# Mixture of experts and channel attention on one core: the input x laid out by partition and loaded in three DMAs instead of four

## The chip, the cores and the metric

The kernel runs on one core of a Trainium2 chip. The metric is device time in microseconds (us) of one execution, as the median of several runs. The engines are TensorE (PE in the profile, its weight loads PEld), VectorE (DVE), ScalarE (ACT), GpSimd (POOL) and SyncE (SP), which here only issues DMAs. SBUF is the on-chip memory of 128 partitions, PSUM the memory that TensorE writes.

## The reference

x has shape (2, 256, 16, 16): two images, 256 channels, 256 positions. Two residual blocks follow each other:

```
x = x + moe(gn(x), gate_w, w1, w2, w3)        # 8 experts, the top 2 of each position
x = x + attention(gn(x), w_qkv, w_proj, b)    # channels attend to channels, 9 best kept
```

`gn` is a group normalization: 32 groups of 8 channels; mean and variance of a group go over its 8 channels and all 256 positions of one image. In `moe` each position's channel vector goes through a gated feed-forward of each expert, `(gelu(x w1) * (x w3)) w2`, and the outputs of its two best experts are added with softmax weights. Everything is in 32-bit floats.

## The kernel before

Channels lie on partitions. 256 channels are two blocks of 128, so x is held in `x_sb` as [128 partitions, 2 blocks t, 2 images b, 256 positions]. Nearly every product is made in three passes on TensorE with operands split into a high and a low part (`w_hi`, `w_lo`, `xn_hi`, `xn_lo`), and ScalarE, GpSimd and DVE make these parts. Each engine runs a program written out by hand, in one order, with semaphores between the engines.

**The start.** SP issues all loads from one queue, in order: four loads of x of 128 KB each (L246 to L248; image 0 block 0, image 0 block 1, image 1 block 0, image 1 block 1), each with a semaphore `x_in[q]` of its own; then the first 256 KB of expert 0's weights (L249, `w_first`), the gate's weights (L250), the rest of expert 0 (L251), experts 1 and 2 (L252, L253), the attention's weights (L254) and the bias (L255). In memory x is [image, channel, position], so one of the four loads reads 128 adjacent pieces of 1 KB, one for each partition.

**The first normalization.** DVE runs `stats_of` (L957, one BATCH_NORM_STATS2 for a 128x256 tile) for each of the four tiles q = 2b + t as it lands (L1029 to L1031). When all four are there, `norm_turned` (L978 to L1003) transposes the statistics, adds them up over groups and writes `neg_mean` (L995) and `variance` (L1003) for all four tiles at once. GpSimd makes `rstd` from the variance (L288). DVE centres the tiles of block 0 (L1008), ScalarE those of block 1 (`centre`, L436 to L441). In between, ScalarE makes the high part of expert 0's first weights (`ab_hi`, waits for `w_first`) and DVE their low part (`first_low`, L1036). Then `norm_hi` (L1015 on DVE, L450 on ScalarE) writes `xn_hi`, on which TensorE's first real product waits (`first_ab`, L690, L697). Until then TensorE runs 34 warm-up products on zeros (L642).

**The rest.** TensorE goes through the experts in a fixed order; weights of later experts are loaded into three buffers as the earlier ones are used up. After the last expert the sum x1 is normalized again and the attention follows, ending with four stores of 128 KB.

Of the kernel before, what the change touches and what calls it, by code (L numbers as in the profile page):

```python
# [28 lines left out]
P = 128  # L29
B, C, N = 2, 256, 256  # L30
T = B * N
CT = C // P
# [20 lines left out]


def build_program(nc, x, w_moe, w_gate, w_attn, bias, out, gate_rows):
    x_v = x.rearrange("b (t p) n -> p t b n", p=P)
    out_v = out.rearrange("b (t p) n -> p t b n", p=P)

    with ExitStack() as ctx:
        def sb(name, shape, dt=F32):  # L60
            return ctx.enter_context(nc.sbuf_tensor(name, shape, dt))

        def sem(name):
            return ctx.enter_context(nc.semaphore(name))


        x_sb = sb("x_sb", [P, CT, B, N])
# [102 lines left out]
        fin_bank = [[bank[6], bank[4]], bank[0:2]]  # L170


        x_in = [sem(f"x_in{q}") for q in range(B * CT)]
        gate_in, bias_in, wl_in = sem("gate_in"), sem("bias_in"), sem("wl_in")
        w_first = sem("w_first")
        w_in = [sem(f"w_in{s}") for s in range(3)]
# [66 lines left out]

        @block.sync
        def _(sp):
            for q in range(B * CT):  # L246
                b, t = q // CT, q % CT
                sp.dma_start(x_sb[:, t, b, :], x_v[:, t, b, :]).then_inc(x_in[q], 16)  # L248
            sp.dma_start(w_raw[:, 0, 0:WAB], w_moe[0:P, 0:WAB]).then_inc(w_first, 16)  # L249
            sp.dma_start(gate_sb[:], w_gate).then_inc(gate_in, 16)  # L250
            sp.dma_start(w_raw[:, 0, WAB:WE], w_moe[0:P, WAB:WE]).then_inc(w_in[0], 16)  # L251
            sp.dma_start(w_raw[:, 1, :], w_moe[P:2 * P, :]).then_inc(w_in[1], 16)  # L252
            sp.dma_start(w_raw[:, 2, :], w_moe[2 * P:3 * P, :]).then_inc(w_in[2], 16)  # L253
            sp.dma_start(wl_raw[:], w_attn).then_inc(wl_in, 16)  # L254
            sp.dma_start(bias_sb[:], bias).then_inc(bias_in, 16)  # L255

            def load(e, s):
                spent = FT if e == 4 else FT * (e - 1)
                sp.wait_ge(wy_hi, spent)
                sp.wait_ge(wy_lo, spent)  # L260
                sp.dma_start(w_raw[:, s, :], w_moe[bass.ds(e * P, P), :]).then_inc(w_in[s], 16)

            load(3, 1)
            sp.wait_ge(rows_ready, 1)
            sp.dma_start(gate_rows, combine_rows[:]).then_inc(rows_out, 16)
            sp.wait_ge(rows_out, 16)
            for k in range(1, E // 2):
                pair = slice(2 * k, 2 * k + 2)
                spread = gate_rows[pair, :].rearrange("(o e) t -> o e t", o=1).to_broadcast([P, 2, T])
                sp.dma_start(gates[:, 2 * k * T:2 * (k + 1) * T].rearrange("p (e t) -> p e t", e=2),  # L270
                             spread).then_inc(gates_in[k], 16)
            load(4, 0)
            load(5, 1)
            load(6, 0)

            sp.dma_start(w_raw[:, 2, :], w_moe[LAST * P:E * P, :]).then_inc(w_in[2], 16)
            for b in range(B):
                sp.wait_ge(res_ready, CT * b + 1)
                sp.dma_start(out_v[:, 0, b, :], res[:, CT * b, :]).then_inc(stored[0], 16)
            sp.wait_ge(stored[0], 16 * B)  # L280
# [151 lines left out]
        def _(act):  # L432
# [2 lines left out]

            def centre(b):  # L436
                q = CT * b + 1
                act.wait_ge(x_in[q], 16)
                act.wait_ge(mean_ready, 1)
                nc.scalar.activation(centred[:, 1, b, :], x_sb[:, 1, b, :], ACT.Identity,  # L440
                                     bias=neg_mean[:, 0, q:q + 1]).then_inc(centred_by_act, 1)  # L441
# [53 lines left out]
            act.wait_ge(ident_made, 1)  # L495
            copy(neg_ident[:], ident[:], scale=-1.0).then_inc(negated, 1)
            centre(0)
            act.wait_ge(w_first, 16)
            ab_hi(0, 0, 0, reused=False)
            centre(1)  # L500
            act.wait_ge(gate_in, 16)
            copy(gate_parts[:, :, 0, :], gate_sb[:].rearrange("p (t e) -> p t e", e=E)).then_inc(gate_hi_ready, 1)
# [436 lines left out]
        def _(dve):  # L939
# [16 lines left out]
            def stats_of(q, src):  # L956
                nc.vector.bn_stats(stats_by_col[:, :, :, q].rearrange("p e m -> p (e m)"), src).then_inc(stats_ready, 1)  # L957
# [68 lines left out]


            dve.wait_ge(moments_zeroed, 1)
            for q in range(B * CT):  # L1029
                dve.wait_ge(x_in[q], 16)  # L1030
                stats_of(q, x_sb[:, q % CT, q // CT, :])  # L1031
            norm_turned(0)
            for b in range(B):
                centre(x_sb, 0, b, 0)
# [273 lines left out]
```

## Time and profile before

| | |
|---|---|
| median of 3 runs | 103.25 us (103.21 to 103.44) |
| the profiled execution | 103.69 us, of which its span is 102.0 us |
| TensorE busy | 95.9 us, 94% of the span |
| DVE busy | 74.3 us, 73% |
| ScalarE busy | 54.0 us, 53% |
| GpSimd busy | 48.5 us, 48% |
| read and written in memory | 9.45 MB and 0.54 MB |

Times of rows count from the span's start. "SPq" is SP's queue of instructions that issue DMAs. The bracket at the end of a row of the timeline tells how long the engine was idle before it, and what ended that. A row of DMA issues gives the time from issue to the landing of the last byte.

### The profile page before, as it was taken

The page shows a single profiled execution, that of the slowest core. Times are in us where ns is not written, and L with a number is a line of the kernel's source. Part 1 is how long each engine was busy: PE and PEld are TensorE (multiplying, and loading weights), DVE is VectorE, ACT ScalarE, POOL GpSimd, SP SyncE. Part 2 cuts the span into 40 slices and gives each one's busy share as a digit, 9 for nine tenths or more (in the row PEclk, how much of TensorE's full clock was granted, in tenths as well). Part 3 has the DMA queues.
Part 4 walks back from the last instruction along what each step waited for, and adds up shares of the span by engine and source line. Part 5 has one row for each costly group of instructions (what it writes and reads, how often), then busy time and mean ns, then how long its engine had stood idle before and what let it go on. Part 6 is the DMA issues. An engine that isn't in the chain of part 4 may idle for free.

```text
span 102.0 us, 1731 instructions
## 1 busy us (share of the span) xinstructions
PE 95.9 (94%) x537; PEld 80.7 (79%) x537; DVE 74.3 (73%) x192; ACT 54.0 (53%) x119; POOL 48.5 (48%) x77
## 2 busy tenths in 40 slices
PE   5985999999999999999999999999999999999890
PEld 3765878778888888788888889899999788899770
DVE  1599458699769688758758455579487999998971
ACT  5139681546561755583483471834332955878430
POOL 6405695990236532733743734684222225468110
DMA  2799940064898003601950000000000000000033
GB/s 59 236 272 374 421 184 0 3 157 165 214 357 355 0 0 46 269 0 45 364 215 0 0 0 0 0 0 6 0 0 3 0 0 0 6 0 0 0 103 103
DMA packets 3336, 10.09 MB, mean 99 GB/s; under 512 B 632, under 2 KB 1656, under 8 KB 3200
## 3 DMA queue, kind: packets, MB, share of 16 engines
q1 hardware_dynamic: 3040, 9.73, 28.0%
q10 hardware_dynamic: 288, 0.26, 0.8%
q8 instruction: 4, 0.07, 0.3%
q14 instruction: 4, 0.03, 0.1%
HBM read 9.45 MB, written 0.54 MB: 98 GB/s over the span
## 4 chain that ended last, share of the span: by engine, by line
PE 84%; DVE 6%; DMA 3%; POOL 2%; issue 1%; ACT 1%; DVEq 0%; SPq 0%; POOLq 0%
PE bank L671 42%; PE bank L758 22%; PE bank L847 6%; PE bank L865 3%; PE bank L697 3%; DMA x_sb<-x 3%; PE bank L858 2%; PE bank L889 2%; PE bank L911 1%; POOL v_lo L291 1%; DVE stats_by_col L957 1%; PE bank L828 1%; PE bank L726 1%; DVE centred L1008 0%; DVE expo L1234 0%
## 5 line engine op out<-in xcount | busy, mean ns | idle before, releaser
L291 POOL TENSOR_TENSOR w_lo<-w_raw,w_hi 128x256 fp32r<-128x256 f32 (+1 forms) x31 | 31.8, 1049 | 27.6 <-ACT w_hi L433 24.4
L433 ACT ACTIVATE h_hi<-h 128x512 fp32r<-128x512 f32 (+1 forms) x18 | 10.5, 585 | 25.8 <-DVE h L1065 25.8
L671 PE MATMUL bank<-xn_lo,w_hi 128*128 128x512 f32 (+1 forms) x68 | 19.7, 371 | 0.0
L671 PE MATMUL bank<-xn_hi,w_lo 128*128 128x512 f32 (+1 forms) x68 | 19.6, 369 | 0.0
L671 PE MATMUL bank<-xn_hi,w_hi 128*128 128x512 f32 (+1 forms) x68 | 19.6, 369 | 0.0
L1056 DVE TENSOR_TENSOR ungated<-gelu,bank 128x512 f32<-128x512 f32 (+1 forms) x18 | 11.3, 627 | 9.4 <-ACT gelu L477 4.8
L1065 DVE TENSOR_TENSOR h<-ungated,gates 128x512 f32<-128x512 f32 (+1 forms) x18 | 15.5, 866 | 0.4
L954 DVE TENSOR_TENSOR h_lo<-h,h_hi 128x512 fp32r<-128x512 f32 (+1 forms) x16 | 10.5, 658 | 6.3 <-ACT h_hi L433 6.2
L433 ACT ACTIVATE w_hi<-w_raw 128x512 fp32r<-128x512 f32 (+1 forms) x32 | 14.9, 509 | 0.1
L671 PEld LDWEIGHTS bank<-xn_hi,w_lo 128*128 128x128 f32 x68 | 12.2, 188 | 2.5 <-POOL w_lo L291 0.2
L671 PEld LDWEIGHTS bank<-xn_hi,w_hi 128*128 128x128 f32 x68 | 12.2, 188 | 2.3
L671 PEld LDWEIGHTS bank<-xn_lo,w_hi 128*128 128x128 f32 x68 | 12.1, 188 | 2.2
L477 ACT ACTIVATE gelu<-bank 128x512 f32<-128x512 f32 (+1 forms) x18 | 9.7, 537 | 4.7 <-PE bank L671 4.3
L758 PE MATMUL bank<-h_hi,w_hi 128*128 128x256 f32 (+1 forms) x44 | 11.2, 336 | 0.0
L758 PE MATMUL bank<-h_lo,w_hi 128*128 128x256 f32 (+1 forms) x44 | 11.1, 333 | 0.0
L758 PE MATMUL bank<-h_hi,w_lo 128*128 128x256 f32 (+1 forms) x44 | 11.0, 331 | 0.0
L758 PEld LDWEIGHTS bank<-h_hi,w_hi 128*128 128x128 f32 x44 | 7.6, 189 | 1.1
L758 PEld LDWEIGHTS bank<-h_hi,w_lo 128*128 128x128 f32 x44 | 7.5, 189 | 0.9
L758 PEld LDWEIGHTS bank<-h_lo,w_hi 128*128 128x128 f32 x44 | 7.5, 189 | 0.8
L642 PE MATMUL bank<-still 128*128 128x256 bf16 x34 | 5.9, 357 | 1.2 <-DVE still L1024 1.2
L288 POOL TENSOR_TENSOR rstd<-variance,minus_half 128x2 f32<-128x2 f32 x4 | 2.9, 720 | 8.7 <-DVE variance L1003 6.1
L642 PEld LDWEIGHTS bank<-still 128*128 128x128 bf16 x34 | 4.3, 128 | 2.6 <-DVE still L1024 1.2
(156 smaller groups left out, 145.6 us busy)
## 6 DMA issues: line engine op xcount, KB each, us to landing
w_raw<-w_moe SPq DMA_DIRECT2D x7, 768.0 KB, 6.5
gates<-gate_rows SPq DMA_DIRECT2D x3, 512.0 KB, 5.0
wl_raw<-w_attn SPq DMA_DIRECT2D x1, 1024.0 KB, 10.0
x_sb<-x SPq DMA_DIRECT2D x4, 128.0 KB, 2.8
w_raw<-w_moe SPq DMA_DIRECT2D x1, 512.0 KB, 4.5
w_raw<-w_moe SPq DMA_DIRECT2D x1, 256.0 KB, 3.5
out<-expo SPq DMA_DIRECT2D x2, 128.0 KB, 1.7
out<-expo ACTq DMA_DIRECT2D x2, 128.0 KB, 1.7
```

What stands on the lines that cost most here:

```text
L291: nc.gpsimd.tensor_tensor(out_, whole, hi.bitcast(F32), ALU.subtract).then_inc(s, 1)
L433: copy = lambda out_, in_, **k: nc.scalar.activation(out_, in_, ACT.Copy, **k)
L477: nc.scalar.activation(gelu[:, f, cols], a_ps[f][:, cols], ACT.Gelu).then_inc(gelu_ready, 1)
L642: mm(into[:, 0:N], still[:, 0:P], still[:, 0:N], start=True, stop=True)
L671: last = mm(ps[:, cols], w, xx, start=(k == 0 and t == 0), stop=(k == 2 and t == CT - 1))
L697: return mm((a_ps, b_ps)[m][0][:, image(b)], w[:, 0, col:col + P], xx[:, t, b, :], start=(k == 0 and b == 0 and t == 0), stop=(k == 2 and ...
L758: done = mm(into(t), w[:, s, c:c + P], hh[:, s, f, cols], start=(t in first and k == 0), stop=(last and k == 2), skip_group_check=True)
L847: last = mm(qk_bank[b][n][:], xx[:, t, b, n * P:(n + 1) * P], w[:, c:c + 2 * C], start=(k == 0 and t == 0), stop=(k == 2 and t == CT - 1))
L865: return mm(s_bank[b][dt][:, 0:C], q[:, b, n, dt * P:(dt + 1) * P], kk[:, b, n, C:2 * C], **flags)
L954: tt_op(out_, whole, hi.bitcast(F32), ALU.subtract).then_inc(s, 1)
L1056: tt_op(ungated[:, s, f, cols], gelu[:, f, cols], b_ps[f][:, cols], ALU.mult).then_inc(ungated_ready, 1)
L1065: tt_op(h[:, f, cols], ungated[:, s, f, cols], gates[:, bass.ds(e * T + cols.start, cols.stop - cols.start)], ALU.mult).then_inc(h_ready, 1)
```

## The change

On the host, x is laid out by partition: row p holds block 0 of image 0, block 0 of image 1, block 1 of image 0 and block 1 of image 1 of partition p, 4 KB in all. SP then issues three loads: block 0 of image 0 and block 0 of image 1 (128 KB each, in pieces of 1 KB that lie 4 KB apart), and block 1 of both images (256 KB, in pieces of 2 KB). DVE takes the tiles in that order, and ScalarE's `centre` waits for the third load.

```
-    x_v = x.rearrange("b (t p) n -> p t b n", p=P)
+    x_v = x.rearrange("p (t b n) -> p t b n", t=CT, b=B)
...
-        x_in = [sem(f"x_in{q}") for q in range(B * CT)]
+        x_in = [sem(f"x_in{k}") for k in range(B + 1)]
...
-            for q in range(B * CT):
-                b, t = q // CT, q % CT
-                sp.dma_start(x_sb[:, t, b, :], x_v[:, t, b, :]).then_inc(x_in[q], 16)
+            for b in range(B):
+                sp.dma_start(x_sb[:, 0, b, :], x_v[:, 0, b, :]).then_inc(x_in[b], 16)
+            sp.dma_start(x_sb[:, 1, :, :], x_v[:, 1, :, :]).then_inc(x_in[B], 16)
...
-                act.wait_ge(x_in[q], 16)
+                act.wait_ge(x_in[B], 16)
...
-            for q in range(B * CT):
-                dve.wait_ge(x_in[q], 16)
-                stats_of(q, x_sb[:, q % CT, q // CT, :])
+            for t in range(CT):
+                for b in range(B):
+                    dve.wait_ge(x_in[B if t else b], 16)
+                    stats_of(CT * b + t, x_sb[:, t, b, :])
...
-        "x": np_(x).reshape(B, C, N),
+        "x": np_(np_(x).reshape(B, CT, P, N).transpose(2, 1, 0, 3).reshape(P, CT * B * N)),
```

## Rows read from the trace of the kernel before

**Rows 1.** The page, its head and its first part.
```profile
span 102.0 us, 1731 instructions
...
PE 95.9 (94%) x537; PEld 80.7 (79%) x537; DVE 74.3 (73%) x192; ACT 54.0 (53%) x119; POOL 48.5 (48%) x77
```
**Rows 2.** The chain that ended last, in order: start us, us, what.
```profile
1.23 2.94 DMA x_sb<-x
...
4.20 1.15 DVE stats_by_col L957 x3
...
8.38 0.36 DVE xn_hi L1015
...
8.88 3.08 PE bank L697 x24
...
90.81 0.73 PE bank L858 x6
```
**Rows 3.** Table by stage: stretch, length, busy by engine, granted clock, DMA share, GB/s.
```profile
20.00:40.00 20.00, 20.00 (x88) 16.19 (x87) 16.58 (x23) 10.23 (x22) 8.80 (x9) 1.00 0.50 160
```
**Rows 4.** Waits from 0 to 16 us: who waited for whom, total, times, longest.
```profile
PE bank L697 <- DVE xn_hi L1015: 1.7, 1, 1.7
```
**Rows 5.** Timeline of DVE in narrow windows at its four `stats_of`.
```profile
2.87 0.43 DVE L957 BATCH_NORM_STATS2 stats_by_col<-x_sb 128x6 f32<-128x256 f32 x1 [1.47 <-DMA x_sb<-x]
...
4.20 0.77 DVE L957 BATCH_NORM_STATS2 stats_by_col<-x_sb 128x6 f32<-128x256 f32 x2 [0.90 <-DMA x_sb<-x]
...
4.90 0.43 DVE L957 BATCH_NORM_STATS2 stats_by_col<-x_sb 128x6 f32<-128x256 f32 x1
```
**Rows 6.** Timeline of SP's queue: the issues of x and of expert weights.
```profile
0.79 1.81 SPq L248 DMA_DIRECT2D x_sb<-x  x4
...
1.70 0.90 SPq L248 DMA_DIRECT2D x_sb<-x  x2
...
2.64 0.43 SPq L249 DMA_DIRECT2D w_raw<-w_moe  x1
...
4.07 0.43 SPq L252 DMA_DIRECT2D w_raw<-w_moe  x1
```
**Rows 7.** DMA issues in narrow windows (x first, third, fourth; experts 0, 1): us to landing.
```profile
x_sb<-x SPq DMA_DIRECT2D x1, 128.0 KB, 2.0
...
x_sb<-x SPq DMA_DIRECT2D x1, 128.0 KB, 2.8
...
x_sb<-x SPq DMA_DIRECT2D x1, 128.0 KB, 2.7
...
w_raw<-w_moe SPq DMA_DIRECT2D x1, 256.0 KB, 3.5
...
w_raw<-w_moe SPq DMA_DIRECT2D x1, 768.0 KB, 6.6
```
**Rows 8.** Table by stretch, columns as in rows 3: the loads of the start.
```profile
3.20:3.60 0.40, 0.40 (x4) 0.28 (x3) 0.10 (x1) 0.24 (x2) 0.40 (x10) 1.00 0.39 115
3.60:4.00 0.40, 0.40 (x4) 0.28 (x3) 0.00 (x0) 0.17 (x1) 0.40 (x2) 1.00 0.95 295
...
4.40:4.80 0.40, 0.40 (x4) 0.30 (x2) 0.40 (x2) 0.00 (x0) 0.00 (x0) 1.00 0.82 302
...
10.00:12.00 2.00, 2.00 (x18) 1.88 (x17) 0.99 (x3) 1.50 (x5) 0.88 (x1) 1.00 1.02 421
```
**Rows 9.** Timeline of ScalarE in narrow windows: when it reads weights.
```profile
6.81 0.51 ACT L440 ACTIVATE centred<-x_sb,neg_mean 128x256 f32<-128x256 f32 x1 [3.04 <-DVE neg_mean L995]
7.22 0.61 ACT L433 ACTIVATE w_hi<-w_raw 128x512 fp32r<-128x512 f32 x1
...
10.72 0.63 ACT L433 ACTIVATE w_hi<-w_raw 128x512 fp32r<-128x512 f32 x1
...
11.76 0.60 ACT L477 ACTIVATE gelu<-bank 128x512 f32<-128x512 f32 x1 [0.41 <-PE bank L697]
```

## The prediction

> **What bounds the kernel now.** I read the page first. Its first part shows TensorE busy for 94% of a span of 102.0 us [rows 1], and the profiled execution took 103.69 us, so 1.69 us lie outside the span. The median of the runs shown is 103.25 us, 0.44 us under that execution; I work out a difference in the span and add it to the median. Busy shares don't say which wait matters, so next comes the chain of work in order of time. It shows two regimes. From 8.88 us on, the chain is matmuls end to end up to 91.53 us [rows 2]; the table by stage has TensorE busy for 20.00 of 20.00 us from 20 to 40, at granted clock 1.00 [rows 3]. In that stretch nothing can be won or lost by a transfer. Before 8.88 us TensorE runs only warm-up products and then waits 1.7 us for `xn_hi` [rows 4]. What sets the start of the real work is one thread: a load of x, the four `stats_of` on DVE, the transposed normalization (L982 to L1003), `centre`, one `first_low`, `norm_hi`, first matmul. From the end of the last `stats_of` (4.90 + 0.43 = 5.33 us [rows 5]) to the first matmul (8.88 us) is 3.55 us, DVE work nearly back to back [rows 2]. A step moved at the front therefore moves the end by as much, and the whole question is when the last `stats_of` ends.
>
> Now the front in detail. SP issues the four loads at 0.79, 1.23, 1.70 and 2.17 us, one each 0.47 us [rows 2, 6]. They take 2.0, 2.9, 2.8 and 2.7 us to land [rows 2, 7], so they land at about 2.8, 4.17, 4.5 and 4.87 us. DVE starts its `stats_of` at 2.87, 4.20, about 4.54 and 4.90 us: the reader is to see that the second was held by its load (0.90 us idle) and that the next two follow one another 0.35 us apart although each takes 0.43 us (successive ones overlap by 0.08) [rows 5]. The fourth starts 0.03 us after its load landed, and would not have started earlier by DVE's own order either: both limits meet at 4.90 us. The table of the DMA engines over the same time shows 295 GB/s at 95% busy from 3.6 to 4.0, but 115 GB/s at 39% from 3.2 to 3.6 [rows 8], when all four loads had long been issued. So the loads are neither paced by issue alone nor by bytes alone: some time is lost per load.
>
> **The change part by part.**
> *The host layout* costs no device time; the same 512 KB are read.
> *The first two loads* are still 128 KB in 1 KB pieces, issued at the same 0.79 and 1.23 us; the pieces are now 4 KB apart in memory instead of adjacent. The trace has no 1 KB piece at such a pitch. The nearest row is the first expert load, 2 KB pieces 6 KB apart: the slice from 4.4 to 4.8 us, in which it has begun to move, runs at 302 GB/s against 295 for the slice of 1 KB pieces [rows 8]. I take zero for the pitch. So x of block 0 lands at 2.8 and 4.17 us, and DVE could take block 0 of image 1 at 4.20 as it now takes block 1 of image 0.
> *The third load* replaces two. It is issued at 1.70 us and carries 256 KB. Its landing is the unknown. From below: on an empty queue a 128 KB load landed 2.0 us after issue [rows 7]; another 128 KB at the best rate that the trace has, 421 GB/s [rows 8], is 0.31 us; 1.70 + 2.0 + 0.31 = 4.01 us. From above: the one load of 256 KB that the trace has, the first expert's, took 3.5 us behind a queue of four [rows 7]; 1.70 + 3.5 = 5.20 us. Between: from the first landing (2.8, or 0.79 + 2.0) to the last (4.87) three loads took 2.08 us, 0.69 each. Bytes at the 295 to 302 GB/s of a busy slice are 0.44 us of that, leaving 0.25 us lost per load. The change moves the same 384 KB after the first landing (1.32 us) with two losses instead of three (0.50 us): 2.79 + 1.82 = 4.61 us. I take this one, as it is nearest to the queue as it stands.
> *The order of `stats_of`.* Now only one of them follows the last landing; after the change two do, both of block 1, 0.35 us apart. The last one ends at landing + 0.03 + 0.35 + 0.43. With 4.61 that is 5.42 us against 5.33 us. DVE's own order (second at 4.20, third 4.55, fourth 4.90) allows 5.33 at best unless the second load also lands earlier.
> *One issue less on SP.* All later loads are issued 0.47 us earlier. That is worth nothing in itself: the first expert's weights (issued 2.64, landed about 6.1 us [rows 6, 7]) are first read by ScalarE at 7.22 us, behind its `centre` of 6.81 us, which waited for `neg_mean` [rows 9]. The thinnest cover is that of expert 1, which lands at 10.7 us (4.07 + 6.6) and is read at 10.72 us [rows 6, 7, 9]. It is nearly nothing, but an earlier issue only widens it, and ScalarE idles 0.41 us right behind it [rows 9], so up to that much delay is free too.
> *ScalarE's wait* in `centre` goes from one x semaphore to another; the wait on `neg_mean`, 2 us later, covers it. No queue gains a wait that isn't covered.
> The sum: minus one lost gap (0.25), plus one more `stats_of` behind the last landing (0.35): +0.1 us. The bounds 4.01 and 5.20 give ends of the last `stats_of` of 4.82 and 6.01 us, so -0.5 and +0.7 us.
>
> **The rivals.** About 0.2 us (0.2%) is what a measurement of this kernel tells from no change.
> *Rival 1, faster: the load queue clears.* If the time lost per load comes from successive loads meeting in the queue, the second load lands earlier as well, and the third nearly at its price on an empty queue. At 4.0 to 4.3 us (4.01, and with one loss of 0.25) the last `stats_of` ends at 4.8 to 5.1: 0.2 to 0.5 us faster, 102.75 to 103.05 us. For it: the slice at 39% busy, and the first load's 2.0 against the others' 2.7 to 2.9 us. Against it: the meeting of the first and the second load, where the largest gap stands (2.8 to 4.17), is left as it is, and DVE can win only if the second load lands before 4.17. By the Trainium skill's page "DMA: Bandwidth & Descriptors", section "Rules for kernel authors", small transfers are best merged into one, and its fit of 2.0 us plus bytes at 436 GB/s (measured on another way of issuing) would give, as an estimate, 1.70 + 2.0 + 0.60 = 4.30 us and a last `stats_of` ending at 5.11, 0.2 us earlier. By that fit the present fourth load would land at 4.47; the trace has 4.87 us, so here it leaves out 0.4 us of queueing.
> *Rival 2, slower: the queue is paced by bytes behind the second load.* The landings after 4.17 follow one another by 0.33 and 0.37 us, which is 128 KB at 354 to 397 GB/s: nothing was lost there. If the time was lost only at the first meeting, the last byte still lands at about 4.87 us, and with two `stats_of` behind it the last ends at 5.68: 0.35 us slower, 103.6 us. It decides from a landing later than 4.72 us on (that gives 5.53, 0.2 us over). For it: those two even steps. Against it: 2 KB pieces and one load fewer should save something.
> *Rival 3: the load isn't done in 2 KB pieces* but in 1 KB pieces as now. Bytes and count of pieces are then those of before, and only issue is saved; that goes the way of rival 2, with a landing no later than 4.87 us. I give it no chance of its own.
>
> **How the numbers follow.** Forecast, within 0.2 us of before: 0.43; its own range is 103.05 to 103.45, with 103.35 us in it as 103.25 + 0.1. Rival 1: 0.22. Rival 2: 0.35. It is larger than rival 1 because my term is already on the slower side, and because two of the three steps between landings showed no loss. The range from 102.95 to 103.7 reaches 0.3 us to the faster side (a landing at 4.22) and 0.45 us to the slower side (a landing at 4.97, 0.1 past rival 2). It leaves out less than half of rival 1, about 0.09, and landings between 4.97 and the bound of 5.20, about 0.09.
>
> **What would show it.** Right: SP issues x at 0.79, 1.23 and 1.70 us and the expert's weights at about 2.17; the first `stats_of` starts near 2.87; the third and fourth follow one landing at about 4.6, 0.35 us apart; the last ends at about 5.4; first matmul 3.55 us after that, and TensorE without a gap to 91 us as now. Wrong: a third load that lands before 4.3 us with the second before 4.0 (rival 1), or after 4.72 (rival 2); a first load later than 2.8 us, which would say that the pitch of 4 KB costs; a first matmul that doesn't move with the last `stats_of`, which would put another wait (the first expert's weights, `rstd` of GpSimd) into the thread; or a granted clock under 1.00 after a longer wait for `xn_hi`.

## The result and the profile after

The change made the kernel slower. 20 runs gave a median of 104.06 us (103.75 to 106.06), 20 runs of the kernel before on the same chip 103.44 us (103.19 to 103.81). The ratio is 1.0057, 95% interval 1.0043 to 1.0070: 0.6 us. Two of the 20, at 105.96 and 106.06, were disturbed; such runs are left out of the ratio, of the table below and of what is worked out from medians, and without them the median is 104.00 us. The profiled execution took 103.90 us with a span of 102.2 us.

First the chain that ended last, in order (start us, us, what), to be read against [rows 2].
```profile
1.71 3.06 DMA x_sb<-x
...
4.79 0.77 DVE stats_by_col L957 x2
...
8.59 0.36 DVE xn_hi L1015
...
9.09 3.07 PE bank L697 x24
...
91.01 0.72 PE bank L858 x6
```
The thread is the same, but its load is now the third one, and two `stats_of` follow it instead of the three that followed the second load in [rows 2]. From the end of the last `stats_of` (4.79 + 0.76 = 5.55) to the first matmul (9.09) are 3.54 us, as before (3.55). The start of `L858` at 91.01 is 0.20 us later than before (90.81), the first matmul 0.21. From the first matmul on this chain takes as long as before.

The timeline of DVE at the four `stats_of`, to be read against [rows 5].
```profile
3.01 0.43 DVE L957 BATCH_NORM_STATS2 stats_by_col<-x_sb 128x6 f32<-128x256 f32 x1 [1.62 <-DMA x_sb<-x]
...
3.98 0.43 DVE L957 BATCH_NORM_STATS2 stats_by_col<-x_sb 128x6 f32<-128x256 f32 x1 [0.54 <-DMA x_sb<-x]
...
4.79 0.76 DVE L957 BATCH_NORM_STATS2 stats_by_col<-x_sb 128x6 f32<-128x256 f32 x2 [0.38 <-DMA x_sb<-x]
```
DVE is idle 0.38 us before the last pair: it waits for the merged load. SP's issues and the DMA issues with the time to landing, against [rows 6] and [rows 7]:
```profile
1.71 0.42 SPq L248 DMA_DIRECT2D x_sb<-x  x1
2.17 0.43 SPq L249 DMA_DIRECT2D w_raw<-w_moe  x1
```
```profile
x_sb<-x SPq DMA_DIRECT2D x1, 128.0 KB, 2.1
...
x_sb<-x SPq DMA_DIRECT2D x1, 128.0 KB, 2.7
...
x_sb<-x SPq DMA_DIRECT2D x1, 256.0 KB, 3.1
...
w_raw<-w_moe SPq DMA_DIRECT2D x1, 256.0 KB, 3.3
```
The merged load lands at about 4.77 us (1.71 + 3.06 by the chain), 0.1 us before the old fourth load in the old profile (4.87), and the last `stats_of` ends 0.78 us after it; the `stats_of` behind the second load (3.98) is off the thread.

**Two profiles aren't two medians.** The two spans differ by 0.2 us, the medians by 0.6. Each run's span is known, and it is its time less 1.7 us. In the profiles of all kernels below whose weights don't wait for the end of x, the span less the first matmul is 93.1 to 93.2 us (102.0 - 8.88 before, 102.2 - 9.09 after), and the first matmul less the end of the last `stats_of` is 3.55. So a run's time tells when its last `stats_of` ended: time - 1.73 - 96.64. The median before, 103.44, then stands for 5.07 us, and for a fourth load that landed at 4.61 at the latest (0.46 us less for one `stats_of`). The median after, 104.00, stands for 5.63 us and a merged load at 4.85 (0.78 us less for two). These four numbers are worked out, not seen. By them the last landing is at least 0.24 us later than before, and 0.32 us is the second `stats_of`. The profile of before (103.69 us) was one of the late executions of that kernel: of the 20 runs four were longer.

### The profile page after: what moved, and what is told of

It is laid out like the page before. It is cut to its first block, busy times and chain, and to the rows that moved or that the text cites. A ratio compares the mean times of both kernels' runs of the same rounds, so it can differ in the third digit from the quotient of the medians.

```text
span 102.2 us, 1730 instructions
## 1 busy us (share of the span) xinstructions
PE 95.5 (93%) x537; PEld 80.6 (79%) x537; DVE 74.4 (73%) x192; ACT 54.0 (53%) x119; POOL 48.6 (48%) x77
## 4 chain that ended last, share of the span: by engine, by line
PE 84%; DVE 5%; DMA 3%; POOL 2%; issue 1%; SPq 1%; ACT 1%; DVEq 0%; POOLq 0%
PE bank L671 41%; PE bank L758 22%; PE bank L847 6%; PE bank L865 3%; PE bank L697 3%; DMA x_sb<-x 3%; PE bank L858 2%; PE bank L889 2%; PE bank L911 1%; POOL v_lo L291 1%; PE bank L828 1%; PE bank L726 1%; SPq L247 1%; DVE stats_by_col L957 1%; DVE centred L1008 0%
```

## The experiments

Each was timed in five rounds against the kernel before on the same chip (its medians were 103.26 to 103.44). Times are medians, ratios with their 95% interval.

| kernel | us | ratio | interval |
|---|---|---|---|
| the change | 104.00 | 1.0057 | 1.0043 to 1.0070 |
| layout alone, 4 KB pitch | 103.82 | 1.0043 | 1.0024 to 1.0063 |
| layout alone, 5 KB pitch | 103.78 | 1.0028 | 1.0009 to 1.0048 |
| layout alone, 2 KB pitch | 103.42 | 1.0005 | 0.9990 to 1.0019 |
| one semaphore for two loads | 103.57 | 1.0014 | 0.9998 to 1.0031 |
| order alone | 103.40 | 1.0014 | 0.9994 to 1.0033 |
| merge, 2 KB pitch | 103.76 | 1.0037 | 1.0019 to 1.0056 |
| merge, memory as before | 103.94 | 1.0058 | 1.0045 to 1.0070 |
| the change, not merged | 103.78 | 1.0043 | 1.0018 to 1.0069 |
| the change, weights later | 103.85 | 1.0057 | 1.0044 to 1.0070 |
| large load first, strided | 103.84 | 1.0050 | 1.0031 to 1.0069 |
| large load first, adjacent | 103.80 | 1.0033 | 1.0013 to 1.0052 |
| two queues, two loads each | 103.39 | 0.9997 | 0.9982 to 1.0012 |
| fourth load on ScalarE | 103.49 | 1.0015 | 0.9998 to 1.0032 |
| two queues, staggered | 103.94 | 1.0059 | 1.0038 to 1.0080 |

**The layout alone.**
```
-    x_v = x.rearrange("b (t p) n -> p t b n", p=P)
+    x_v = x.rearrange("p (t b n) -> p t b n", t=CT, b=B)
```


> x laid out by partition, but the four loads of 128 KB, their order and the four stats as in the kernel before: the layout alone. Theory A (the price is one more stats operation behind the last landing, and the bytes pace the queue whatever their layout): no change, 103.45 us, within 0.15 us of before. Theory B (1 KB pieces that lie 4 KB apart land later than adjacent ones): some 0.3 us slower, 103.7 to 103.8 us, with the fourth load landing 0.3 us later than in the kernel before. Theory C (the first weights' load, issued 0.47 us earlier, takes its share from the last bytes of x): no change, as its issue stays at 2.64 us.

0.45 us slower by the ratio, with four loads and nothing merged. The chain has the third load on the thread and two `stats_of` behind it:
```profile
1.70 3.01 DMA x_sb<-x
4.73 0.82 DVE stats_by_col L957 x2
```
The price that I had set at zero is there. Theory A falls as the whole story. A load raises its semaphore in 16 steps as its parts land, and the trace keeps the time of each. Here 15 of the third load's 16 steps had come by 4.20 us and the last at 4.71; of the fourth's, 15 by 4.55 and the last at 5.09, on which the last `stats_of` started. In this execution it is one part of a load that is late, and not its bytes as a whole.

**The merge alone**, with x in memory as before, so that the third load reads two stretches in 1 KB pieces.
```
-    x_v = x.rearrange("p (t b n) -> p t b n", t=CT, b=B)
+    x_v = x.rearrange("b (t p) n -> p t b n", p=P)
```


> x in memory as before, but three loads, the third with block 1 of both images in 1 KB pieces, and the order of the stats as after the change: the merge alone. Theory A: 0.35 us slower than before, 103.8 us, from the second stats behind the last landing. Theory B: the same 0.35 us, and so 0.3 us better than the changed kernel. Theory C: as bad as the changed kernel, about 104.05 us, as the weights are issued at 2.17 us here too. If the count of pieces matters, it is slower than the changed kernel.

As slow as the change, without its layout. In its profile the merged load took 3.29 us from issue, and DVE was idle for 1.14 us before the last pair:
```profile
5.01 0.76 DVE L957 BATCH_NORM_STATS2 stats_by_col<-x_sb 128x6 f32<-128x256 f32 x2 [1.14 <-DMA x_sb<-x]
```
So the two prices, 0.45 and 0.6, don't add up to the change's 0.6.

**The weights held a little**, and **the large load first**.
```
+            sp.wait_ge(x_in[0], 16)
             sp.dma_start(w_raw[:, 0, 0:WAB], w_moe[0:P, 0:WAB]).then_inc(w_first, 16)
```


> The changed kernel, but SP issues the first weights only when the first load of x has landed, at about 2.9 us instead of 2.17 (before the change it was 2.64). Theory A: no change against the changed kernel, 104.05 us, unless the weights become late. Theory B: the same. Theory C: the third load of x lands some 0.3 us earlier, 103.75 us; the extra stats operation (0.35 us) stays.

```
-            for b in range(B):
-                sp.dma_start(x_sb[:, 0, b, :], x_v[:, 0, b, :]).then_inc(x_in[b], 16)
-            sp.dma_start(x_sb[:, 1, :, :], x_v[:, 1, :, :]).then_inc(x_in[B], 16)
+            sp.dma_start(x_sb[:, 0, :, :], x_v[:, 0, :, :]).then_inc(x_in[B], 16)
+            for b in range(B):
+                sp.dma_start(x_sb[:, 1, b, :], x_v[:, 1, b, :]).then_inc(x_in[b], 16)
```


> x laid out by partition, three loads, but the one of 256 KB comes first (block 0 of both images, 2 KB pieces), then block 1 image by image: one stats operation behind the last landing, as before the change, and the weights issued 0.47 us earlier, as after it. Theory A: the 0.35 us are gone and one issue slot is saved, so equal to before or up to 0.3 us faster, 103.15 to 103.45 us. Theory B: 0.2 to 0.3 us slower than before, as two loads are still strided, 103.7 us. Theory C: also 103.7 us, for the weights that come closer behind x.

Holding the weights to the landing of the first load changed nothing that shows (1.0057 as the change itself, each within 0.0014), so their earlier issue isn't the cause, and theory C falls in this form. With the large load first only one `stats_of` follows the last landing, and it is still 0.5 us slower: the last 128 KB, issued at 1.70 us, took 3.25 us to land.

**Pitch and distance.** x block by block, so that the 1 KB pieces of a load lie 2 KB apart; then rows padded to 5 KB.
```
+    x_v = x.rearrange("(t p) (b n) -> p t b n", p=P, b=B)
```


> As the layout alone, four loads in the order of before, but with pieces of 1 KB that lie 2 KB apart instead of 4 KB (block by block, row p holds both images). Theory B (the pitch is what costs): between before and the 4 KB pitch, 0.1 to 0.3 us slower than before, 103.4 to 103.6 us. Theory D (any load that isn't one adjacent stretch of 128 KB costs): as at 4 KB, 0.45 us slower, 103.75 us. If the layout cost of the first look was chance: no change.

```
+    x_v = x[:, 0:CT * B * N].rearrange("p (t b n) -> p t b n", t=CT, b=B)
```


> The layout alone again, four loads as before, but each partition's row padded from 4 KB to 5 KB. If it is the even pitch of 4 KB that is dear: no change, 103.4 us. If distance is (pieces spread over 640 KB, each load touching every row): as at 4 KB, 0.45 us slower, 103.85 us.

At 2 KB the layout is free (1.0005), at 5 KB it costs (1.0028, above nothing by its interval). So some cost is there without an even 4 KB. The intervals set 4 KB apart from 2 KB; that of 5 KB touches both.

**The large load first, each load one adjacent stretch.**
```
+    x_pair = x[0:P, :].rearrange("p (b n) -> p b n", b=B)
+    x_one = x[P:C, :].rearrange("(b q) (h n) -> b (q h) n", b=B, h=2)
...
+            sp.dma_start(x_sb[:, 0, :, :], x_pair).then_inc(x_in[B], 16)
+            for b in range(B):
+                sp.dma_start(x_sb[:, 1, b, :], x_one[b]).then_inc(x_in[b], 16)
```


> Three loads, each one adjacent stretch of memory: block 0 of both images (256 KB, 2 KB pieces) first, then block 1 image by image (128 KB, 1 KB pieces); one stats operation behind the last landing. Theories B and D: the 0.5 us that the large load first cost in the strided layout is gone, so equal to before or up to 0.3 us faster, 103.0 to 103.3 us. Theory E (the 256 KB load itself, or the weights that come one slot earlier, make the last bytes late): still 0.3 to 0.5 us slower, 103.6 to 103.8 us.

Theory E: 0.35 us slower without any stride. Which half of that theory it is, the 256 KB load or the weights one slot earlier, this run doesn't tell. Its last load is again late (start, length):
```profile
1.70 3.21 DMA x_sb<-x
```

**The second `stats_of` by itself, and the order.**
```
-                dve.wait_ge(x_in[q], 16)
+                dve.wait_ge(x_in[q if q < 2 else B * CT - 1], 16)
```


> The kernel before with all its loads, but the third stats operation waits for the fourth load's semaphore, so that two stats follow the last landing. Every theory has 0.35 us slower than before for it, 103.65 us, if DVE is free when the fourth load lands; near zero if the third stats usually ends up waiting for DVE and not for its load.

```
-            for q in range(B * CT):
+            for q in (0, 2, 1, 3):
```


> The kernel before with its four loads and stats in the changed order (block 0 of both images, then block 1 of both), memory as before. Every theory: no change, 103.4 us, within 0.15 us. If the jump between images costs, the merge alone owes part of its 0.6 us to it.

The first leaves out the wait for the third load. One semaphore for the last two costs 0.15 us by the ratio, and its interval just takes in nothing. By the median that is less than 0.35, which fits a kernel before whose fourth `stats_of` often starts late by DVE's own order, behind a late second or third load, as it nearly did in [rows 5]; the interval reaches up to 0.32 us and leaves it open. The profile shows the pair behind one landing:
```profile
2.17 2.22 DMA x_sb<-x
4.41 0.77 DVE stats_by_col L957 x2
```
These are the four loads of the kernel before, from the same queue, and here they landed at 2.81, 3.35, 3.83 and 4.39 us (the last of each load's 16 steps in the trace), against 2.77, 4.17, 4.51 and 4.88 in the old profile. The median, 103.57 us, stands for an end at 5.20 and so for a fourth load that has landed by 4.42.

The order alone can't be told from no change.

**The merge at 2 KB pitch, and the change without the merge.**

The first against the changed kernel, the second against the layout alone:
```
-    x_v = x.rearrange("p (t b n) -> p t b n", t=CT, b=B)
+    x_v = x.rearrange("(t p) (b n) -> p t b n", p=P, b=B)
```


> The changed kernel's three loads, their order and its semaphores, but x lies block by block with 2 KB rows: the first two loads in 1 KB pieces 2 KB apart (free in the four-load run), the third one adjacent stretch of 256 KB. If the layout's price and the merge's price add up and only the 4 KB pitch is dear: 0.15 to 0.35 us slower than before (the extra stats), 103.55 to 103.75 us. If the merged load itself lands late, as the merge alone says (0.6 us): 103.9 to 104.0 us, and the layout adds nothing to it.

```
-            for q in range(B * CT):
-                dve.wait_ge(x_in[q], 16)
+            for q in (0, 2, 1, 3):
+                dve.wait_ge(x_in[q if q % CT == 0 else B * CT - 1], 16)
```


> All of the change but the merged DMA: 4 KB pitch, block 0 of both images first, four loads, and both stats of block 1 wait for the fourth load. If the merge itself costs nothing: 0.6 us slower than before, as the change. If it gains its issue slot: slower than the change, 0.7 us and more. If the merge is what makes the last bytes late: 0.45 us slower, as the layout alone.

0.4 us and 0.45 us (the second one's loads are issued in the changed order too). The second one, too, leaves out the wait for the third load. So most of the cost is there without the 4 KB pitch, and most of it is there without the merged DMA; in both, two `stats_of` stand behind the last landing. What each adds to the other, some 0.15 to 0.2 us, lies within the intervals (about 0.2 us either way).

**Weights held until all of x has landed**, in four kernels (with three loads the wait is on `x_in[B]`).
```
+            sp.wait_ge(x_in[B * CT - 1], 16)
             sp.dma_start(w_raw[:, 0, 0:WAB], w_moe[0:P, 0:WAB]).then_inc(w_first, 16)
```


> The kernel before, with the first weights issued only when the last load of x has landed (at about 4.5 us instead of 2.64). The base of the next three. x lands at its own pace, the fourth load at about 4.2 to 4.4 us if the weights behind it delay it, as before (about 4.55) if not. The weights land at 7 us or later, which alone can cost 0 to 0.5 us.

> The layout alone (four loads, 4 KB pitch) with the weights held in the same way. Theory F (strided pieces land later by themselves): 0.45 us slower than the kernel before with held weights. Theory G (only the weights that follow in the queue make them late): within 0.15 us of it.

> The changed kernel with the weights held until its third load has landed. Theory F: 0.6 us slower than the kernel before with held weights. Theory G: 0.15 to 0.35 us slower, for the second stats behind the last landing, less what its landing gains by being issued at 1.70 us.

> The merge at 2 KB pitch with the weights held until its third load has landed. Theory F: 0.35 us slower than the kernel before with held weights, and 0.2 us faster than the change with held weights. Theory G: equal to the change with held weights.

The times (103.63, 103.84, 104.07 and 103.87 us; ratios 1.0038, 1.0034, 1.0065 and 1.0041, each plus or minus 0.3%) can't be compared as meant: the late weights stop TensorE further on. In the change with held weights it waits 0.9 us behind ScalarE's copy of the gate's products, in the layout with held weights 0.5 us (the view of waits, TensorE, from 9 to 40 us):
```profile
PE bank L736 <- ACT v L434: 0.9, 1, 0.9
```
```profile
PE bank L736 <- ACT v L434: 0.5, 1, 0.5
```
The landings can be read. The chains have the last load of x, in the order before, layout, change, merge at 2 KB:
```profile
2.17 2.38 DMA x_sb<-x
```
```profile
2.17 2.39 DMA x_sb<-x
```
```profile
1.70 3.02 DMA x_sb<-x
```
```profile
1.70 2.86 DMA x_sb<-x
```
That is 4.55, 4.56, 4.72 and 4.56 us. In these four executions, with nothing behind it in the queue, the merged load, issued 0.47 us earlier, lands when the fourth load lands or a little later, and the layout makes no difference; one execution of each is little, given how far landings vary. The table of the DMA engines has the bytes; here the kernel before and the change, both with held weights, columns as in rows 3:
```profile
2.40:2.80 0.40, 0.40 (x4) 0.28 (x3) 0.00 (x0) 0.00 (x0) 0.26 (x2) 1.00 0.86 269
2.80:3.20 0.40, 0.40 (x4) 0.28 (x3) 0.14 (x1) 0.00 (x0) 0.26 (x2) 1.00 0.58 172
3.20:3.60 0.40, 0.40 (x4) 0.28 (x3) 0.40 (x2) 0.24 (x2) 0.40 (x10) 1.00 0.95 277
3.60:4.00 0.40, 0.40 (x4) 0.28 (x3) 0.22 (x1) 0.17 (x1) 0.40 (x2) 1.00 0.70 241
4.00:4.40 0.40, 0.40 (x3) 0.29 (x2) 0.16 (x1) 0.00 (x0) 0.10 (x2) 1.00 0.05 18
```
```profile
2.40:2.80 0.40, 0.40 (x4) 0.27 (x3) 0.00 (x0) 0.00 (x0) 0.26 (x2) 1.00 0.94 310
2.80:3.20 0.40, 0.40 (x4) 0.27 (x3) 0.07 (x1) 0.00 (x0) 0.25 (x2) 1.00 0.81 200
3.20:3.60 0.40, 0.40 (x4) 0.27 (x3) 0.40 (x2) 0.23 (x2) 0.40 (x10) 1.00 0.65 225
3.60:4.00 0.40, 0.40 (x4) 0.27 (x3) 0.29 (x1) 0.18 (x1) 0.40 (x3) 1.00 0.61 230
4.00:4.40 0.40, 0.40 (x3) 0.28 (x2) 0.00 (x0) 0.00 (x0) 0.11 (x2) 1.00 0.10 36
```
From 2.4 to 4.0 us the rates of the four slices sum to 959 GB/s for the kernel before and to 965 for the change, times 0.4 us 384 and 386 KB: the same bytes at the same pace with one load fewer, and in both next to nothing is left after 4.0 us.

**Loads from two queues**, in search of a faster front.
```
+            for q in (1, 3):
+                b, t = q // CT, q % CT
+                act.dma_start(x_sb[:, t, b, :], x_v[:, t, b, :]).then_inc(x_in[q], 16)
             nc.scalar.preload_act_table(ACT.Gelu)
```


> The kernel before with the four loads issued from two queues, two from SP and two from ScalarE, all by about 1.7 us, and the weights by 1.7 us. If issue sets the last landing, it lands up to 0.9 us earlier and the kernel is up to 0.5 us faster, 102.8 us. If bytes and stalls set it: no change, or slower by some 0.3 us, as the weights come closer behind x (theory C, E).

```
+            act.wait_ge(still_ready, 1)
+            act.dma_start(x_sb[:, CT - 1, B - 1, :], x_v[:, CT - 1, B - 1, :]).then_inc(x_in[B * CT - 1], 16)
```


> The kernel before, with the fourth load alone issued from ScalarE's queue at about 1.25 us (after a wait on DVE's first memset) instead of from SP at 2.17 us; the weights then go at 2.17 us. If the front is set by when the last 128 KB are asked for: the fourth stats ends at about 4.65 us instead of 5.0, 0.3 us faster, 103.1 us. If two queues only share the same bytes and the first loads land later for it, as with two loads on each: no change.

```
+            act.wait_ge(still_ready, 1)
+            for q in (1, 3):
```


> The kernel before with the loads on two queues, SP 0.79 and 1.23 us, ScalarE 1.2 and 1.7 us (after a wait on DVE's first memset), so that the first load has the engines to itself. If the fourth stats can follow a landing at 4.2 us: it ends at 4.7, 0.3 us faster, 103.1 us. If the second and third landings are shared and late, as with the fourth load alone on ScalarE: no change, 103.3 to 103.5 us.

None beats the kernel before. With two loads on each queue all four are issued by 1.7 us, but the first two share the engines, and DVE begins at 3.56 us instead of 2.87 and then has four in a row:
```profile
3.56 1.41 DVE L960 BATCH_NORM_STATS2 stats_by_col<-x_sb 128x6 f32<-128x256 f32 x4 [2.17 <-DMA x_sb<-x]
```
It ends at 4.97 us in this execution (103.35 us); by the medians, both 103.39 us on that chip, this kernel and the one before end their `stats_of` at the same time, 5.02 us. With the fourth load alone on ScalarE, it landed at 3.80 us, before the second at 3.96, and the last `stats_of` still ended at 5.07 us: DVE had three in a row left behind the second load. Staggered, the last load took 3.39 us from issue, and the kernel is 0.6 us slower, which neither expectation had.

## Why the prediction was wrong

The forecast of 103.35 us missed, and 104.06 us lies above its range. By its own steps:

- *The front sets the end, one for one.* It does: 3.55 us from the last `stats_of` to the first matmul in both, no gap behind, clock 1.00.
- *Two `stats_of` behind the last landing, 0.35 us apart.* It is so (0.34 us apart, 0.76 for the pair). The experiment with one semaphore put 0.15 us on it, with an interval from nothing to 0.32.
- *The third load's landing, 4.61 us.* This step failed. The 0.25 us charged to each load is no price of a load. In the profile of before all of the loss sits in the second load, of which 12 of 16 steps had come by 3.37 us and the last at 4.17 (one packet of 1 KB took 0.91 us, from 2.68 to 3.59; their median is 0.05); behind it the landings were even, which rival 2 had seen. In the run with one semaphore the same four loads took 1.58 us from the first landing to the last, against 1.32 for the bytes: 0.09 us lost per load. So by that run there was little to gain from one load fewer. In the change the merged load landed at 4.77 in the profile and, as worked out, 4.85 by the median. The held runs agree: the bytes of x move at the same pace with three loads as with four, and the merged load lands no earlier than the fourth (4.56 to 4.72 against 4.55).
- *Zero for the 4 KB pitch.* This failed too. The row that I took it from, 2 KB pieces 6 KB apart at 302 GB/s, was a rate; what counts is when the last part of a load lands. The layout alone costs 0.45 us in the queue as it is, and nothing that shows in the landing in the one execution without weights behind it. Which part of the pieces' distance does it, and how the weights behind enter, stays open.
- *The base.* This failed as well. I carried a difference worked out against a profile to a median, and the profiled execution was a late one: its last `stats_of` ended at 5.33 us, the median run's at 5.07 as worked out. The forecast landing of 4.61 is where the fourth load lands in a typical run at the latest (by 4.42 in the run with one semaphore), and was no gain even if it had come true. Besides, the kernel before took 103.44 us by the median of 20 runs, not the 103.25 of three: 0.19 of the 0.71 us between forecast and result.

With these the sum comes out: 0.09 us as forecast, 0.24 for the landing, with the pitch in it (4.85 for 4.61), 0.26 for the base (5.33 for 5.07), less 0.03 for the pair (0.78 us behind the landing for 0.81), are the 0.56 us between the medians.

- *One issue less is worth nothing.* Right in the sum: ScalarE read the first weights at 7.44 us, behind its `centre` as before. But the sentence that an earlier issue only widens the cover was wrong for expert 1: in this profile its weights, issued 0.47 us earlier, came later than before (11.33 us against 10.69), ScalarE waited 0.51 us for them, and the product's `gelu` followed without an idle gap. The slack of 0.41 us [rows 9] took it up.
```profile
11.35 0.63 ACT L433 ACTIVATE w_hi<-w_raw 128x512 fp32r<-128x512 f32 x1 [0.51 <-DMA w_raw<-w_moe]
11.97 0.60 ACT L477 ACTIVATE gelu<-bank 128x512 f32<-128x512 f32 x1
```
- *The rivals.* Rival 2, given 0.35, had the mechanism: the last bytes keep their time and the second `stats_of` is added. Its end of the last `stats_of`, 5.68 us, is near the 5.63 of the median run; that it had 0.35 us for the difference where the chip has 0.6 comes from the same late base. What the pitch and the merged load do on top of the second `stats_of` depends on which is taken away first: without the merged load 0.45 us remain and the merge adds 0.15, without the 4 KB pitch 0.4 remain and the pitch adds 0.2, both additions within the intervals. Rival 1 didn't happen, though the second load did land earlier than in the old profile. The estimate of 4.30 us from the fit in the Trainium skill's "DMA: Bandwidth & Descriptors" (section "Anatomy of one DMA — SWDGE (gpsimd) path") was 0.47 us too early against the profile's 4.77. The same page's advice in "Rules for kernel authors" to merge small transfers did not pay here either: of these 128 KB loads, no kernel that merged two was faster than the one before. Rival 3 can be set aside: the page counts 272 packets under 2 KB fewer, of which 256 are the pieces of block 1 (before, then after):
```profile
DMA packets 3336, 10.09 MB, mean 99 GB/s; under 512 B 632, under 2 KB 1656, under 8 KB 3200
```
```profile
DMA packets 3192, 10.09 MB, mean 99 GB/s; under 512 B 616, under 2 KB 1384, under 8 KB 3056
```

Shown, then: the place (the front), that the merged load brought no earlier last landing, and that layout and merge each cost without the other. Not settled: why the last part of a strided or a 256 KB load is late, and what the weights that follow in the queue have to do with it. Traces of one execution each, while the runs of one kernel differ by 0.6 to 0.7 us, don't tell it.

## What to carry to other kernels

Merging loads whose consumer takes them piece by piece puts the consumer's work for all but one piece behind the last landing. Here that was 0.32 us behind the landing and 0.15 us of time when put in by itself; the landing, which was to pay for it, didn't move up, though the load was issued 0.47 us earlier. Before a difference is worked out from a profiled execution, see where its time stands among the runs, and above all where the one term stands that the change touches. A loss per transfer that is worked out from one execution should be looked for in a second one: here it was 0.25 us in one and 0.09 in another, with the same loads.

## What the runs showed of the hardware

With four loads of 128 KB in 1 KB pieces, weights behind them in the queue, the kernel took no longer when the pieces lay 2 KB apart (1.0005), but 0.3 to 0.45 us longer at 5 and 4 KB. A load's landing can hang on one part of it: with the 4 KB pitch 15 of 16 steps of the third load had come by 4.20 us and the last at 4.71. Issuing half of the loads from a second queue brought the first landing from 2.8 to 3.5 us and no gain at the end. With a large load in front of the small ones the last small one, issued at 1.70 us, took 3.2 us from issue to landing; in the order of before, adjacent and issued at 2.17 us, it took 2.2 to 2.7 us.
